# Ten probability tiles, transposes of maxima over a full ring, and value batches of four in the last slot

## The chip, the cores and the metric

The kernel runs on all eight cores of one Trainium2 chip. Two cores share one of four sequences. The time is the device time in microseconds of the slowest core. Three runs of the kernel before gave 241.07, 243.18 and 243.97 us; the median is 243.18 us.

## The reference

The reference is a two-layer model over x of 4 sequences, 1024 positions and 128 features, with a layer norm after each of four blocks:

```python
x = _layernorm(x + _L0_attn_ref(x, ...))   # 8 heads, 2 key groups, keys and values of rank 32
x = _layernorm(x + _L0_ffn_ref(x, rhs))    # rows and columns quantised to int8, one 128x128 product
x = _layernorm(x + _L1_attn_ref(x, ...))   # 16 heads of 8 features, rotary positions
x = _layernorm(x + _L1_ffn_ref(x, ...))    # 128 -> 512 -> 128, ternary weights, exact GELU
```

Both attentions are causal: scores, softmax along the keys, product with the values. The ternary weights come from each matrix's mean absolute value.

## The kernel before, in words

Positions are cut into eight tiles of 128, in four pairs. In layer 0 each core handles whole pairs (`c` = 0 to 3) for two key groups; in layer 1 it owns one tile of each pair, called a slot (`s` = 0 to 3), so that slot 3 has the most keys, eight tiles. This makes 12 groups of attention: 8 of layer 0 and 4 of layer 1, the last in four units of four heads.

For each group three chains run.

- **Maxima** (`max`): TensorE writes scores with queries along the partitions (line 770, tiles `ps_s`), and VectorE takes the maximum of each row (line 1206, or line 1203 with the causal mask added on the diagonal, whose unused sums go to `scratch`).
- **Exps** (`exp`): TensorE writes scores with keys along the partitions (line 786, two tiles `ps_st`); the negated maximum is in two extra rows of the query operand, so the score comes out shifted. ScalarE takes the exponential into a ring of probability tiles `probs` (line 818), and GpSimd zeroes the masked part of diagonal tiles (line 925).
- **Values** (`values`): TensorE multiplies the probability tiles of a batch with the values into `ps_acc` (lines 733 and 736 in layer 0, line 728 in layer 1). In layer 1 a key tile takes four heads' products side by side, each into 32 partitions. One batch there has two key tiles. ScalarE copies the finished sums (`take`, line 825), and an F round transposes them back (line 659).

The maxima reach the query operand through a fourth chain, for each of 15 batches of maxima: a `split` on VectorE (lines 1136 to 1138) reduces the pieces, copies, and subtracts, so that high and low part stand in `nms`; an X round on TensorE transposes them (line 655); ScalarE copies the result to `mrow` (line 806); two DMAs of SP's queue write it into the rows of the query operand (line 591).

Everything else is a *round*: a few matmuls into one of two tiles `ps_pt`, which ScalarE or VectorE then empties. Rounds K, Q, QD and V project the input, A, Y, QX, FF, XT, KS, QS and V1 carry a pair from layer 0 to the operands of layer 1, and A1, Z, XT3, H and O end layer 1. H and O are the last block for slots 0 to 2 together and for slot 3; H needs ScalarE's GELU table (`gelu`), and `exp_back` loads the table of exponentials again.

The order of each engine's work is written out ahead by a planner in the kernel's own Python (`engine_orders`, lines 262 to 370). It plays chains of steps against a clock for each engine: a step is ready when what it needs is done in the plan (`needs_of`), its costs stand in `COST`, and inputs count as landed at the times in `LANDS`. Among steps that are ready on an engine it takes the one of highest urgency: the longest path of costs behind it plus `BONUS`. Each engine executes its list strictly in that order, so a step whose input is late holds all that stands behind it. Three steps of the opening read the large weight pack `packB`: `abs` (line 872, ScalarE: sums of absolute weights, for the ternary scales), `rhs` (from line 1171, VectorE: quantised weights) and the WVO round (line 637).

Of the kernel before, what the change touches and what calls it, by code (L numbers as in the profile page):

```python
# [29 lines left out]
P = 128  # L30
# [13 lines left out]
UNITS1 = 4  # L44
# [81 lines left out]
ST_RING, S_RING, ACC_RING, PT_RING, PROBS_RING, MROW_RING = 2, 3, 1, 2, 7, 3  # L126
# [19 lines left out]
def mlp_slots(first):  # L146
# [7 lines left out]
LANDS = {"WQ": 4900, "K": 5000, "V": 8000, "WVO": 14000, "rhs": 14000, "abs": 14000, "QD": 5000, "Q": 5000}  # L154
# [3 lines left out]
    "WQ": (('pe', 800), ('dve', 200)), "K": (('pe', 860), ('act', 480), ('dve', 600)), "QD": (('pe', 870), ('act', 480), ('dve', 600)),  # L158
# [47 lines left out]
def needs_of(step):  # L206
# [15 lines left out]
    if kind == "max":  # L222
        out = [(("max", n - S_RING), 0)] if n >= S_RING else []
        if l == 0:
# [15 lines left out]
    if name == "split":  # L240
        return [(("max", batch_steps(arg)[-1]), 0)]
    if name == "H":
        return [p("gelu", arg[0])]
    if name == "gelu":
# [4 lines left out]
        "X": lambda: [p("split", arg)] + ([moved("X", arg - MROW_RING)] if arg >= MROW_RING else []),  # L249
# [12 lines left out]
def engine_orders():  # L262
# [133 lines left out]
def two_blocks(nc, xT_d, xr_d, packA_d, packB_d, rope_d, b2_d, qrows_d, krows_d, out_d):  # L396
    ctx = ExitStack()
    with ctx:
# [886 lines left out]
```

## Time and profile before

| | before |
|---|---|
| median of three runs | 243.18 us |
| profiled execution | 242.79 us |
| its span on the slowest core (core 1) | 240.8 us |
| spans of the eight cores | 237.5 to 240.8 us |
| busy: TensorE, VectorE, ScalarE, GpSimd | 218.0, 169.9, 123.1, 77.5 us |

The span is the time from the first to the last instruction of the program on one core; about 2 us of the execution lie around it. TensorE's busy time has matmuls that overlap, with modelled ends, so where two versions are compared the starts of matmuls say more than their durations. A group of rows below gives what one view of the profile answered; times are microseconds from the span's start unless marked as ns.

### The profile page before, as it was taken

The page shows a single profiled execution, that of the slowest core. Times are in us where ns is not written, and L with a number is a line of the kernel's source. Part 1 is how long each engine was busy: PE and PEld are TensorE (multiplying, and loading weights), DVE is VectorE, ACT ScalarE, POOL GpSimd, SP SyncE. Part 2 cuts the span into 40 slices and gives each one's busy share as a digit, 9 for nine tenths or more (in the row PEclk, how much of TensorE's full clock was granted, in tenths as well). Part 3 has the DMA queues.
Part 4 walks back from the last instruction along what each step waited for, and adds up shares of the span by engine and source line. Part 5 has one row for each costly group of instructions (what it writes and reads, how often), then busy time and mean ns, then how long its engine had stood idle before and what let it go on. Part 6 is the DMA issues. An engine that isn't in the chain of part 4 may idle for free.

```text
span 240.8 us, 4765 instructions; the slowest of 8 cores (237.5 to 240.8 us)
## 1 busy us (share of the span) xinstructions
PE 218.0 (91%) x1524; PEld 127.3 (53%) x1524; DVE 169.9 (71%) x571; ACT 123.1 (51%) x242; POOL 77.5 (32%) x131
## 2 busy tenths in 40 slices
PE   7984989999989899997999999998899999997752
PEld 2652646565456355653563367575455565643632
DVE  0485798989999999698897589997349877201321
ACT  2214533555443556175345645756556776788320
POOL 8200110112799754323523124255411110112131
PEclk9996799999999999999999999999679999998875
DMA  6994003330000003220331221000123000000000
GB/s 110 338 144 161 2 4 98 78 81 14 1 0 5 11 1 81 60 60 26 80 83 38 78 68 35 1 3 1 36 77 79 13 3 2 3 3 11 10 12 11
DMA packets 9783, 11.57 MB, mean 48 GB/s; under 512 B 2450, under 2 KB 7442, under 8 KB 9490
## 3 DMA queue, kind: packets, MB, share of 16 engines
q1 hardware_dynamic: 9664, 11.06, 18.2%
q0 software_dynamic: 96, 0.23, 0.7%
q8 instruction: 12, 0.20, 0.3%
q14 instruction: 11, 0.09, 0.1%
HBM read 4.59 MB, written 0.26 MB: 20 GB/s over the span
## 4 chain that ended last, share of the span: by engine, by line
PE 65%; DVE 10%; DMA 8%; POOL 7%; issue 5%; ACT 3%; POOLq 0%; DVEq 0%; ACTq 0%
PE ps_st L786 16%; PE ps_s L770 13%; PE ps_acc L728 10%; PE ps_acc L736 10%; DMA packB<-packB_in 6%; DVE scratch L1203 3%; PE ps_pt L711 2%; PE ps_pt L716 2%; PE ps_pt L659 2%; PE ps_pt L632 2%; DMA packA<-packA_in 1%; POOL tern L984 1%; POOL tern L986 1%; PE ps_acc L733 1%; PE ps_pt L689 1%
## 5 line engine op out<-in xcount | busy, mean ns | idle before, releaser
L818 ACT ACTIVATE probs<-ps_st 128x512 f32<-128x512 f32 x152 | 84.4, 595 | 46.7 <-PE ps_st L786 46.4
L1203 DVE CUSTOM_DVE_ANT_0 scratch<-ps_s,causal 128x256 f32<-128x256 f32 (+3 forms) x128 | 63.5, 518 | 10.1 <-PE ps_s L770 9.1
L925 POOL TENSOR_SCALAR_AFFINE_SELECT probs<-probs 128x512 f32<-128x512 f32 (+1 forms) x40 | 21.7, 546 | 104.3 <-ACT probs L818 103.8
L1206 DVE TENSOR_REDUCE mx<-ps_s 128x1 f32<-128x512 f32 x64 | 43.9, 686 | 8.4 <-PE ps_s L770 7.9
L786 PE MATMUL ps_st<-queries,KF 102*128 102x512 f32 x80 | 34.4, 463 | 1.6 <-ACT probs L818 1.5
L736 PE MATMUL ps_acc<-probs,V 128*64 128x512 f32 x128 | 34.5, 617 | 0.0
L770 PE MATMUL ps_s<-KT,queries 96*128 96x512 f32 (+2 forms) x96 | 33.0, 411 | 1.5 <-issue 0.6
L770 PE MATMUL ps_s<-KF,queries 100*128 100x512 f32 (+1 forms) x96 | 31.8, 386 | 0.0
L786 PE MATMUL ps_st<-queries,KT 98*128 98x512 f32 x72 | 27.3, 427 | 0.0
L728 PE MATMUL ps_acc<-probs,V 128*9 128x128 f32 x640 | 26.6, 287 | 0.0
L770 PEld LDWEIGHTS ps_s<-KT,queries 96*128 96x128 f32 x96 | 16.9, 194 | 10.4 <-DVE mx L1203 4.0
L728 PEld LDWEIGHTS ps_acc<-probs,V 128*9 128x9 f32 x640 | 14.0, 93 | 12.7 <-issue 10.5
L786 PEld LDWEIGHTS ps_st<-queries,KF 102*128 102x128 f32 x80 | 15.5, 198 | 9.8 <-ACT probs L818 7.3
L770 PEld LDWEIGHTS ps_s<-KF,queries 100*128 100x128 f32 x96 | 16.5, 189 | 7.3 <-issue 2.8
L786 PEld LDWEIGHTS ps_st<-queries,KT 98*128 98x128 f32 x72 | 12.5, 191 | 11.0 <-ACT probs L818 10.2
L825 ACT ACTIVATE OT<-ps_acc 128x512 f32<-128x512 f32 x12 | 7.2, 597 | 16.2 <-PE ps_acc L733 12.4
L949 POOL TENSOR_SCALAR var<-mv 128x2 f32<-128x2 f32 (+1 forms) x16 | 3.7, 232 | 36.2 <-DVE mv L1018 36.0
L1124 DVE TENSOR_TENSOR tern<-ps_pt,tern 128x128 f32<-128x128 f32 x4 | 1.2, 291 | 17.3 <-PE ps_pt L716 17.2
L736 PEld LDWEIGHTS ps_acc<-probs,V 128*64 128x64 f32 x128 | 6.3, 134 | 9.7 <-issue 7.4
L632 PE MATMUL ps_pt<-xT,QHLm 128*96 128x256 f32 x32 | 10.3, 453 | 0.7 <-DVE KT L1043 0.4
L950 POOL TENSOR_TENSOR rstd<-var,minus_half 128x2 f32<-128x2 f32 (+1 forms) x16 | 10.2, 640 | 1.3
L1203 DVE DVE_READ_ACCUMULATOR2_ANT mx<- 128x1 f32 x128 | 10.6, 83 | 0.0
(146 smaller groups left out, 277.5 us busy)
## 6 DMA issues: line engine op xcount, KB each, us to landing
queries<-QHLm SPq DMA_DIRECT2D x48, 64.0 KB, 2.0
queries<-QHL SPq DMA_DIRECT2D x24, 64.0 KB, 2.0
KF<-QHL SPq DMA_DIRECT2D x48, 32.0 KB, 1.9
packB<-packB_in SPq DMA_DIRECT2D x1, 1477.0 KB, 14.9
rope<-rope_in SPq DMA_DIRECT2D x1, 1024.0 KB, 18.1
xT<-xT_in SPq DMA_DIRECT2D x2, 256.0 KB, 6.3
xr<-xr_in SPq DMA_DIRECT2D x1, 512.0 KB, 16.0
packA<-packA_in SPq DMA_DIRECT2D x1, 368.0 KB, 3.3
```

What stands on the lines that cost most here:

```text
L632: last = pe.matmul(pt[0:SPLIT_ROWS, col(k, PAIR)], wq3[:, g, 2 * jp + k, :], xT[:, PAIR * c:PAIR * c + PAIR], start=True, stop=True)
L659: last = pe.transpose(pt[:, col(k)], OT[:, arg % 2, col(k)], ident[:, :])
L728: last = pe.matmul(acc[BLOCK * j:BLOCK * j + HD1 + 1, P * u:P * u + P], V1[:, i, HU * u + j, :], pr[:, P * j:P * j + P], start=(u == 0 and ...
L736: last = pe.matmul(acc[64 * u:64 * u + 64, :], V0[:, i, g, :], pr, start=(i == 0), stop=False, skip_group_check=True, tile_position=(0, 64 ...
L770: pe.matmul(ps_s[m % S_RING][:, 0:wide], q, k, start=True, stop=True).then_inc(s_full, 1)
L786: pe.matmul(out[:, :], k, q, start=True, stop=True).then_inc(st_full, 1)
L818: act.activation(probs[:, e % PROBS_RING, :], ps_st[e % ST_RING][:, :], ACT.Exp, scale=SCALE[GROUPS[E_STEPS[e][0]][0]]).then_inc(st_free, 1)
L825: act.activation(OT[:, G % 2, :], ps_acc[G % ACC_RING][:, :], ACT.Copy).then_inc(acc_free, 1)
L925: return pool.affine_select(out=view, in_=view, compare_op=ALU.is_ge, fill=0.0, base=0, pattern=[[0, heads], [1, P]], channel_multiplier=-1)
L950: pool.tensor_tensor(rstd[:, k, 0:tiles], var[:, k, 0:tiles], minus_half[:, 0:tiles], ALU.pow).then_inc(rstd_ready, 1)
L1203: dve.tensor_tensor_reduce(out=scratch[:, m % 2, 0:w], in0=src, in1=(causal0, causal1)[l][:, 512 - w:512], scale=1.0, scalar=LOWEST, op0=A ...
L1206: dve.reduce_max(dst, src, axis=AX.X).then_inc(s_free, 1)
```

## The change

- The ring of probability tiles has ten places, not seven.
- `nm`, `nms`, `mx` and `mrow` become rings of four places (`NM_RING`), and the X round transposes the whole ring, 128 columns, in place of the 8 to 32 columns of one batch. Each batch's rows then stand at their own partitions of `mrow`. GpSimd fills `nms` with zeros in the opening.
- A split makes two reductions, straight into `nm` and `nms`, in place of a reduction and a copy. It waits for the X round before it, because that round reads the whole ring.
- Value batches of slot 3 hold four key tiles, not two: eight batches, not sixteen.
- `scratch` is bfloat16.
- In the planner, packB's users are due at 19500 in place of 14000, two costs differ, urgencies differ for Z and `hi`, and a new table `EARLY` shifts the urgency of single steps: the first GELU block up by 20000, norm4 of slot 1 and the exps of group 10 slightly down. So all the written-out orders may differ.

```diff
-            cuts = [steps[k:k + 2] for k in range(0, len(steps), 2)]
+            w = 4 if c == 3 else 2
+            cuts = [steps[k:k + w] for k in range(0, len(steps), w)]
...
-ST_RING, S_RING, ACC_RING, PT_RING, PROBS_RING, MROW_RING = 2, 3, 1, 2, 7, 3
+ST_RING, S_RING, ACC_RING, PT_RING, PROBS_RING, NM_RING = 2, 3, 1, 2, 10, 4
...
-LANDS = {..., "WVO": 14000, "rhs": 14000, "abs": 14000, "QD": 5000, "Q": 5000}
+LANDS = {..., "WVO": 19500, "rhs": 19500, "abs": 19500, "QD": 5000, "Q": 5000}
-    "WQ": (('pe', 800), ('dve', 200)), ...
+    "WQ": (('pe', 720), ('dve', 200)), ...
-    ... "A1": (('pe', 110), ('act', 160)),
+    ... "A1": (('pe', 137), ('act', 160)),
...
+        k = batch_of(G, u)
+        out += [(("part", "split", k - NM_RING), 0)] if k >= NM_RING and n == batch_steps(k)[0] else []
...
-        return [(("max", batch_steps(arg)[-1]), 0)]
+        return [(("max", batch_steps(arg)[-1]), 0)] + ([r("X", arg - 1)] if arg else [])
...
-        return weight[step] + BONUS.get(step[1], 0) + (HOLDS if step[0] == "round" and n else 0)
+        if step[0] in ("exp", "values", "max"):
+            name = step[0]
+            of = (E_STEPS[step[1]] if name == "exp" else M_STEPS[step[1]] if name == "max" else E_STEPS[V_BATCHES[step[1]][0]])[0]
+        else:
+            name, of = step[1:] if len(step) > 2 else step
+        return weight[step] + BONUS.get(name, 0) + EARLY.get(f"{name} {of}", 0) + (HOLDS if step[0] == "round" and n else 0)
...
-BONUS: "Z": 5000, "hi": 40000
+BONUS: "Z": -100000, "hi": 0
+EARLY = {
+    "gelu 0": 20000, "norm4 1": -1000, "exp 10": -300,
+}
...
-        scratch = sb("scratch", [P, 2, 512])
-        warm = scratch[:, 0, 0:256].bitcast(BF16)
-        mx = sb("mx", [P, len(BATCHES), UNITS1 * HU, 2])
-        nm = sb("nm", [P, len(BATCHES), UNITS1 * HU])
-        nms = sb("nms", [P, len(BATCHES), 2 * UNITS1 * HU], F32R)
-        mrow = sb("mrow", [2 * UNITS1 * HU, MROW_RING, P], F32R)
+        scratch = sb("scratch", [P, 2, 512], BF16)
+        warm = scratch[:, 0, :]
+        mx = sb("mx", [P, NM_RING, UNITS1 * HU, 2])
+        nm = sb("nm", [P, NM_RING, UNITS1 * HU])
+        nms = sb("nms", [P, NM_RING, 2 * UNITS1 * HU], F32R)
+        mrow = sb("mrow", [NM_RING * 2 * UNITS1 * HU, P], F32R)
...
+        def row_of(k):
+            return 2 * UNITS1 * HU * (k % NM_RING)
...
-                    last = pe.transpose(pt[0:cols, 0:P], raw(nms[:, arg, 0:cols]), ident[:, :])
+                    last = pe.transpose(pt[:, 0:P], raw(nms[:, :, :]).rearrange("p r n -> p (r n)"), ident[:, :])
...
-                        if arg >= MROW_RING:
-                            act.wait_ge(max_in[arg - MROW_RING], 32)
-                        copy_out(name, arg, mrow[0:rows, arg % MROW_RING, :], pt[0:rows, 0:P])
+                        if arg >= NM_RING:
+                            act.wait_ge(max_in[arg - NM_RING], 32)
+                        part_of = slice(row_of(arg), row_of(arg) + rows)
+                        copy_out(name, arg, mrow[part_of, :], pt[part_of, 0:P])
...
+            pool.memset(raw(nms[:, :, :]), 0.0)
...
+                if k:
+                    dve.wait_ge(*full("X", k - 1))
+                else:
+                    dve.wait_ge(const_done, 1)
                 dve.wait_ge(s_free, steps_of[-1] + 1)
-                then(dve.tensor_reduce(nm[:, k, 0:cols], mx[:, k, 0:cols, 0:pieces], AX.X, ALU.max, negate=True))
-                then(dve.tensor_copy(nms[:, k, 0:cols], nm[:, k, 0:cols]))
-                dve.tensor_tensor(nms[:, k, cols:2 * cols], nm[:, k, 0:cols], raw(nms[:, k, 0:cols]), ALU.subtract).then_inc(batch_done, 1)
+                steps[0] += 1
+                dve.tensor_reduce(nm[:, r, 0:cols], mx[:, r, 0:cols, 0:pieces], AX.X, ALU.max, negate=True).then_inc(dve_chain, 1)
+                then(dve.tensor_reduce(nms[:, r, 0:cols], mx[:, r, 0:cols, 0:pieces], AX.X, ALU.max, negate=True))
+                dve.tensor_tensor(nms[:, r, cols:2 * cols], nm[:, r, 0:cols], raw(nms[:, r, 0:cols]), ALU.subtract).then_inc(batch_done, 1)
...
+                    if k >= NM_RING and m == batch_steps(k)[0]:
+                        dve.wait_ge(batch_done, k - NM_RING + 1)
```

## Rows read from the trace of the kernel before

**Rows 1.** Busy time per engine, core 1, 27 to 215 us; columns as headed.
```profile
core 1: us, PE busy (x) PEld busy (x) DVE busy (x) ACT busy (x) POOL busy (x), PEclk, DMA share, GB/s
27.00:215.00 188.00, 181.15 (x1359) 104.19 (x1358) 150.00 (x494) 105.21 (x207) 65.76 (x99) 0.98 0.14 36
```

**Rows 2.** Waits, ScalarE: who waited for whom, total us, times, longest.
```profile
ACT probs L818 <- PE ps_st L786: 46.4, 72, 2.5
...
ACT tern L872 <- DMA packB<-packB_in: 3.2, 1, 3.2
```

**Rows 3.** Order of time, core 1: start, length, instruction, [idle before it and its releaser].
```profile
19.04 0.63 ACT L872 ACTIVATE tern<-packB 128x512 f32<-128x512 f32 x1 [3.20 <-DMA packB<-packB_in]
...
21.62 0.38 PE L655 MATMUL ps_pt<-ident,nms 128*16 128x128 f32 x1 [3.07 <-DVE queries L1052]
...
22.80 2.02 PE L632 MATMUL ps_pt<-xT,QHLm 128*96 128x256 f32 x4
...
26.61 0.98 PE L786 MATMUL ps_st<-queries,KT 98*128 98x512 f32 x2
```

**Rows 4.** The page's slices: TensorE's granted clock, in tenths of full speed.
```profile
PEclk9996799999999999999999999999679999998875
```

**Rows 5.** Order of time, core 5, the same stretch.
```profile
16.68 0.63 ACT L872 ACTIVATE tern<-packB 128x512 f32<-128x512 f32 x1 [0.76 <-DMA packB<-packB_in]
...
20.45 1.10 PE L632 MATMUL ps_pt<-xT,QHLm 128*96 128x256 f32 x4 [0.33 <-DVE queries L1052]
...
23.41 0.73 PE L786 MATMUL ps_st<-queries,KT 98*128 98x512 f32 x2 [0.64 <-DMA queries<-mrow]
```

**Rows 6.** Line 674's matmuls, core 1, then core 5: durations, first and last start.
```profile
L674 PE MATMUL ps_pt<-ident_b,qb x8: 217/218/219, 62.5 to 152.5; 128*128 128x128 bf16 x8
...
L674 PE MATMUL ps_pt<-ident_b,qb x8: 216/218/219, 59.0 to 148.9; 128*128 128x128 bf16 x8
```

**Rows 7.** Spans and mean granted clock, two of the eight cores.
```profile
core 1: 240.8 us, clock 0.946
...
core 5: 237.5 us, clock 0.959
```

**Rows 8.** Order of time, TensorE's matmuls, core 1, 184 to 193 us.
```profile
184.58 0.40 PE L786 MATMUL ps_st<-queries,KF 102*128 102x512 f32 x1
184.82 0.28 PE L655 MATMUL ps_pt<-ident,nms 128*8 128x128 f32 x1
185.02 0.62 PE L728 MATMUL ps_acc<-probs,V 128*9 128x128 f32 x16
...
191.75 0.40 PE L770 MATMUL ps_s<-KF,queries 100*128 100x512 f32 x1
192.08 0.63 PE L728 MATMUL ps_acc<-probs,V 128*9 128x128 f32 x16
...
192.97 0.40 PE L770 MATMUL ps_s<-KF,queries 100*128 100x512 f32 x1
193.21 0.39 PE L786 MATMUL ps_st<-queries,KF 102*128 102x512 f32 x1
```

**Rows 9.** Order of time, ScalarE's exps in slot 3, core 1.
```profile
201.85 1.09 ACT L818 ACTIVATE probs<-ps_st 128x512 f32<-128x512 f32 x2 [0.59 <-PE ps_st L786]
...
211.09 1.09 ACT L818 ACTIVATE probs<-ps_st 128x512 f32<-128x512 f32 x2 [0.17 <-PE ps_st L786]
```

**Rows 10.** Order of time, core 1: the last value batch.
```profile
224.53 0.80 PE L728 MATMUL ps_acc<-probs,V 128*9 128x128 f32 x16
```

**Rows 11.** Groups by line and shape: count, busy us, mean ns, idle before.
```profile
L925 POOL TENSOR_SCALAR_AFFINE_SELECT probs<-probs 128x512 f32<-128x512 f32 x24 | 15.3, 637 | 45.3 <-ACT probs L818 45.0
...
L659 PEld LDWEIGHTS ps_pt<-ident,OT 128*128 128x128 f32 x48 | 5.6, 141 | 4.6 <-issue 3.0 <-DVE wsc L1060 0.8
...
L655 PEld LDWEIGHTS ps_pt<-ident,nms 128*8 128x8 f32 x4 | 0.3, 83 | 0.7 <-issue 0.7
```

**Rows 12.** Order of time, VectorE, core 1: a split.
```profile
204.66 0.16 DVE L1136 TENSOR_REDUCE nm<-mx 128x4 f32<-128x8 f32 x1
...
205.06 0.16 DVE L1138 TENSOR_TENSOR nms<-nm,nms 128x4 fp32r<-128x4 f32 x1
```

More of the change, by code:

```diff
@@ L153 @@
 CHAIN = {"exp": 600, "values": 500, "max": 700}
-LANDS = {"WQ": 4900, "K": 5000, "V": 8000, "WVO": 14000, "rhs": 14000, "abs": 14000, "QD": 5000, "Q": 5000}
+LANDS = {"WQ": 4900, "K": 5000, "V": 8000, "WVO": 19500, "rhs": 19500, "abs": 19500, "QD": 5000, "Q": 5000}
 DMA_TIME, DMA_ISSUE = 1800, 600
@@ L157 @@
 COST = {
-    "WQ": (('pe', 800), ('dve', 200)), "K": (('pe', 860), ('act', 480), ('dve', 600)), "QD": (('pe', 870), ('act', 480), ('dve', 600)),
+    "WQ": (('pe', 720), ('dve', 200)), "K": (('pe', 860), ('act', 480), ('dve', 600)), "QD": (('pe', 870), ('act', 480), ('dve', 600)),
     "V": (('pe', 1200), ('act', 480)), "WVO": (('pe', 590), ('dve', 330)), "RHS": (('pe', 60), ('dve', 195)),
@@ L248, in needs_of @@
         "Q": lambda: [r("WQ", arg)], "QD": lambda: [r("WQ", arg[0])], "RHS": lambda: [p("rhs")], "SUM": lambda: [p("abs")], "ternary": lambda: [r("SUM")],
-        "X": lambda: [p("split", arg)] + ([moved("X", arg - MROW_RING)] if arg >= MROW_RING else []),
+        "X": lambda: [p("split", arg)] + ([moved("X", arg - NM_RING)] if arg >= NM_RING else []),
         "F": lambda: [(("take", arg), 0)], "A": lambda: [r("F", KV0 * arg + 1)], "Y": lambda: [r("A", arg), r("WVO")], "norm1": lambda: [r("Y", arg)],
@@ L374 @@
 BONUS = {
[3 rows of a table removed]
+    "X": 200000, "F": 60000, "ternary": 5000, "XT": 5000, "Z": -100000, "split": 60000, "WVO": 10000, "abs": 5000, "V1": 5000,
+    "norm1": -20000, "KS": 20000, "A": 60000, "FF": 5000, "norm2": -5000, "Y": 9000, "V": 5000, "norm4": 200000, "norm3": 0, "lo": 200000,
+    "heads": -5000, "SUM": -5000, "gelu": 10000, "QX": 60000, "A1": 0, "XT3": 0, "own": -10000, "rot": 60000, "take": 20000, "Q": -8000,
+    "hi": 0,
+}
+EARLY = {
+    "gelu 0": 20000, "norm4 1": -1000, "exp 10": -300,
 }
@@ L585, in _ @@
                     for h in range(2):
-                        src = mrow[cols * h:cols * h + cols, arg % MROW_RING, :]
+                        src = mrow[row_of(arg) + cols * h:row_of(arg) + cols * h + cols, :]
                         if l == 0:
@@ L651, in fill @@
                 elif name == "X":
-                    G, u0, n = BATCHES[arg]
-                    cols = 2 * n * (2 * REP if GROUPS[G][0] == 0 else HU)
                     pe.wait_ge(batch_done, arg + 1)
-                    last = pe.transpose(pt[0:cols, 0:P], raw(nms[:, arg, 0:cols]), ident[:, :])
+                    last = pe.transpose(pt[:, 0:P], raw(nms[:, :, :]).rearrange("p r n -> p (r n)"), ident[:, :])
                 elif name == "F":
@@ L1134, in split_maxima @@
                 pieces = 1 + max(M_STEPS[m][4] for m in steps_of) // 512
+                r = k % NM_RING
+                if k:
+                    dve.wait_ge(*full("X", k - 1))
+                else:
+                    dve.wait_ge(const_done, 1)
                 dve.wait_ge(s_free, steps_of[-1] + 1)
-                then(dve.tensor_reduce(nm[:, k, 0:cols], mx[:, k, 0:cols, 0:pieces], AX.X, ALU.max, negate=True))
-                then(dve.tensor_copy(nms[:, k, 0:cols], nm[:, k, 0:cols]))
-                dve.tensor_tensor(nms[:, k, cols:2 * cols], nm[:, k, 0:cols], raw(nms[:, k, 0:cols]), ALU.subtract).then_inc(batch_done, 1)
+                steps[0] += 1
+                dve.tensor_reduce(nm[:, r, 0:cols], mx[:, r, 0:cols, 0:pieces], AX.X, ALU.max, negate=True).then_inc(dve_chain, 1)
+                then(dve.tensor_reduce(nms[:, r, 0:cols], mx[:, r, 0:cols, 0:pieces], AX.X, ALU.max, negate=True))
+                dve.tensor_tensor(nms[:, r, cols:2 * cols], nm[:, r, 0:cols], raw(nms[:, r, 0:cols]), ALU.subtract).then_inc(batch_done, 1)
             def part(name, arg):
@@ L1196, in _ @@
                     col = 2 * j + t if l == 0 else HU * (u - BATCHES[k][1]) + j
-                    dst, src = mx[:, k, col, k0 // 512:k0 // 512 + 1], ps_s[m % S_RING][:, 0:w]
+                    if k >= NM_RING and m == batch_steps(k)[0]:
+                        dve.wait_ge(batch_done, k - NM_RING + 1)
+                    dst, src = mx[:, k % NM_RING, col, k0 // 512:k0 // 512 + 1], ps_s[m % S_RING][:, 0:w]
                     diagonal = k0 + w == (P * (2 * c + t + 1) if l == 0 else PAIR * (c + 1))
```

5 rows, old and new, of tables (BONUS, COST) are left out of this document.

## The prediction

> **What bounds the kernel now.** I read the busy time of the long middle first, then the list of waits, then the order of time around the largest stall, on the slowest core and on one that doesn't have it, and last the spacing of TensorE's instructions in slot 3.
>
> From 27 to 215 us TensorE is busy 181.15 of 188 us, VectorE 150.0 and ScalarE 105.2 [rows 1]. TensorE is the engine to relieve there, with 6.9 us idle in all; VectorE comes close behind. The list of waits shows ScalarE held 46.4 us by score matmuls, and in no row by a value product [rows 2]: nothing waits for one of the seven probability tiles to come free.
>
> The largest single stall is early. ScalarE reaches the sums of absolute weights (line 872) at 15.83 us and waits 3.20 us for packB, which lands at 19.0; the copies of query rounds are queued behind it, VectorE and TensorE behind those, so that the first transpose of maxima starts after 3.07 us of an idle TensorE [rows 2, 3]. Behind the stall the granted clock drops, to a mean of 0.6 and 0.7 of full speed in the fourth and fifth of the page's forty slices [rows 4], so partly to 1.2 GHz: four matmuls of line 632 take 2.02 us. Core 5 is the experiment without the stall: packB landed there earlier, ScalarE waited 0.76 us, the same four matmuls took 1.10 us and the first score pair started at 23.41 us, where core 1 has it at 26.61 [rows 3, 5]. The lead stays: the quantised transposes of line 674 start at 62.5 and 152.5 us on core 1, at 59.0 and 148.9 on core 5 [rows 6], and the spans end 3.3 us apart [rows 7]. Work behind the stall is dense enough to carry an early loss to the end.
>
> In slot 3 a batch of two key tiles is dear. From the matmul at 191.75 to the one at 193.21, with a value batch and two matmuls of 512 columns between, 1.46 us pass; without a batch such matmuls follow each other at 0.24 us (192.97 to 193.21), so three steps are 0.72 and the batch costs 0.74 [rows 8]. Its 16 matmuls of 128 columns run four abreast, four steps of 0.11 each (what a lone transpose of 128 columns adds, below): 0.44. The other 0.30 is entering the narrow form (0.33 against 0.24 from the matmul before) and leaving it. Meanwhile ScalarE waits 0.6 us for TensorE before a pair of exps [rows 9]: TensorE paces the slot's first half.
>
> **The change, part by part.**
>
> *packB's due time, 14000 to 19500.* Three steps are moved in the written-out orders: the two sums on ScalarE (2 × 0.63, 1.3 us [rows 3]), the weight scales on VectorE (line 1171, eight short instructions), and the WVO round, which stands behind both anyway. No DMA moves, and SP and POOL get nothing new in front. The planner's clock runs behind the trace (due at 14000, reached at 15.83), so a due time of 19500 should come at about 21 us, behind the landing at 19.0. On every core the wait then goes, and the query copies and the first transpose of maxima run ahead of the sums. Worth on the slowest core: down to core 5's span, 240.8 − 237.5 = 3.3 us [rows 7]. Bounds: 2.0 us, if the moved sums find no cover and put their 1.3 us back on the path; 4.1, the 3.3 plus the 0.76 that core 5 loses too. What is late next is the row DMA of the first maxima, for which core 5's TensorE waited 0.64 us [rows 5]. The moved work falls where both engines wait for TensorE, which is its cover. I take **−3.3**.
>
> *Slot 3 in batches of four.* Sixteen batches become eight: eight entries and exits less, 8 × 0.30 = 2.4 us. About two of them lie in the slot's end, where ScalarE no longer waits so long (0.17 us at 211 us [rows 9]), so 6 × 0.30 = 1.8. Against it, the last batch stands behind the last probability tile and now holds two more tiles: 0.44 at full clock; I add 0.5. Nothing hides that, since the copy of the finished sums follows the last batch (at 224.53, 0.80 long [rows 10]). **−1.3**; bounds −2.4 and +0.9 (nothing saved, the two tiles at 1.2 GHz).
>
> *Transposes in full mode.* Fifteen X rounds load 128 columns instead of 8 to 32: 141 ns as in line 659, against 83 [rows 11]. Weight loads run under the matmul before; uncovered it is 15 × 0.06 = 0.9. What the narrow form costs now: with an X between score and value batch the two are 0.44 apart (184.58 to 185.02), without one 0.33 (191.75 to 192.08) [rows 8], so X costs 0.11 and shows no drain of its own. I take 0, bounds −0.5 (a third of the 0.11 saved on each) and +0.9. The Trainium skill (TensorE: Matmul & The Clock Gate, section on LDWEIGHTS) speaks against the change here: a load takes its columns over 1.2 GHz, an estimate of 107 against 7 ns, which would make this part +1.5 us and the sum 238.6. The trace agrees in sign, with 141 against 83.
>
> *Splits.* A copy between two waits becomes a second reduction with no wait ahead of it. Reduction to end of subtraction is 0.56 us now (204.66 to 205.22) [rows 12]; one hand-over of about 0.1 goes. 15 × 0.1 = 1.5 us of VectorE, of which I count a quarter, **−0.4**, since TensorE paces most stretches; bounds 0 and −1.5. The new wait for the X round before holds VectorE's later maxima if that round is late, but a whole batch of maxima lies between. The fill of nms on POOL stands in the opening, where the other engines wait for packA: nothing; without that cover it is one more fill like the others there, well under the 0.4.
>
> *Ten tiles, four rings, new urgencies.* No exp waits for a tile now [rows 2], so three more take no wait away by themselves; they let the planner put scores further ahead. Together with the changed urgencies (Z last, the first GELU block earlier, hi lower) this rewrites every engine's order, which I can't read from rows of before. Most that it could give is the idle of the middle, 6.9 us [rows 1]; as much could open anew. I take a tenth, **−0.7**, and ±3 as bounds.
>
> Sum, on the profiled execution, 242.79 us for a span of 240.8: 242.8 − 3.3 − 1.3 − 0.4 − 0.7 = **237.1 us**. That execution is 0.2% under the median of 243.18. A measurement of this kernel tells about 2% from no change: under 238.3 is faster, over 248.0 slower.
>
> **Rivals.**
>
> *The stall alone goes* (chance 0.26). Slot 3 turns out paced by the round trip score, exp, value product, and the longer last batch eats what is left; orders come out even. For it: ScalarE's wait shrinks to 0.17 us at 211 us. Against it: the 0.6 us at 202 us [rows 9]. 242.8 − 3.3 = 239.5 us, within 2%.
>
> *Drains at each narrow transpose* (0.06). If every X pays an entry and an exit as a value batch does, full mode gives 15 × 0.30 = 4.5 us more: 237.1 − 4.5 = 232.6. The 0.11 of an X without a gap speaks against it [rows 8]. The Trainium skill (TensorEngine Tiling, Key Properties) states that a change of tiling mode drains the engine; by that rule a narrow transpose between full matmuls would pay twice. The trace agrees for the value batches alone.
>
> *TensorE held by batches of four* (0.10), slower than before. A batch waits for the exp of its fourth tile (and, in every second batch, for POOL's mask) with all of TensorE's queue behind it. If the planner puts it right behind its own last score, TensorE stands for that exp, 0.55 us (half a pair [rows 9]), eight times: 4.4; and for a mask of 0.64 us four times [rows 11]: 2.6. Together 7.0, which swallows the batches' own gain: 242.8 − 3.3 − 0.4 + 7.0 = 246.1, and over 248.0 if the idle time lowers the granted clock in the slot as it did at 22.8 us [rows 3], which cost those four matmuls 0.9 us. It decides from 0.46 us of waiting per batch: eight times that is the 3.7 of stall and splits. Against it: a planner that counts the exp and fills the gap, and ten tiles for it to do so.
>
> **How the numbers follow.** Forecast 0.58, the stall alone 0.26, drains 0.06, held TensorE 0.10. The forecast's own range, with the bounds' half widths (1.0, 1.6, 0.7, 0.7, 3) put together by the root of their squares, 3.7, is 233.4 to 240.8. The range that I give is 233.0 to 241.0: it takes in the stall-alone case with an even order, leaves out most of the drains and the slower case and what lies outside the forecast's ends, together 2 in 10. Faster: two thirds of the forecast, 0.39, all of the drains, 0.06, and a third of the stall-alone case (under 238.3 with a better order), 0.09: 0.54. Slower: the half of the held case in which the clock falls, and 0.01 for an order worse than its bound: 0.06. The rest, 0.40, is within 2%.
>
> **What would show it.** Stall: no wait of line 872 for packB over 0.3 us, and line 674 first at 59 us or earlier on the slowest core; wrong if another wait stands between 16 and 24 us. Batches: eight groups of 32 matmuls in slot 3, at about 1.2 us from entry to the next score; wrong if TensorE's idle time ahead of them grows by over 0.3 us each. Transposes: the X matmul at the same 0.27 to 0.29, loads at 141 ns. Splits: 0.46 us. Order: idle of TensorE between the two anchor stretches not above 7 us. A new stall of over 3 us anywhere, or the first GELU block behind the last exp, would make the prediction wrong.

## The result, and the profile after

| | before | after |
|---|---|---|
| median of the runs | 242.66 us (19 runs) | 240.37 us (19 runs) |
| ratio after to before, 95% interval | | 0.9914 [0.989, 0.9938] |
| profiled execution | 242.79 us | 240.54 us |
| span on the slowest core | 240.8 us (core 1) | 238.6 us (core 7) |

The ratio compares fast runs alone (in a slow run the cores of a die show a lower granted clock), so it makes 2.1 us where the medians are 2.3 apart. The change gives 0.9%: real, but within 2%, where 237.1 us and a gain of over 2% had been forecast as likeliest. Time went out at one place and came in at two. Lines of the changed kernel from 655 on are 15 to 25 higher: 655 is 670, 674 is 689, 728 is 743, 786 is 801, 818 is 833, 872 is 888, 925 is 942, 1026 is 1043.

**Gone: the stall for packB.** Order of time, core 5 of the kernel after, ScalarE and then TensorE in the opening; the last row is core 1's:

```profile
20.65 0.59 ACT L854 ACTIVATE queries<-ps_pt 96x512 fp32r<-96x512 f32 x1 [1.69 <-PE ps_pt L648]
21.15 0.62 ACT L888 ACTIVATE tern<-packB 128x512 f32<-128x512 f32 x1
...
18.34 0.33 PE L670 MATMUL ps_pt<-ident,nms 128*128 128x128 f32 x1 [0.32 <-DVE queries L1069]
...
23.41 0.51 PE L801 MATMUL ps_st<-queries,KT 98*128 98x512 f32 x1 [0.99 <-DMA queries<-mrow]
...
23.50 0.51 PE L801 MATMUL ps_st<-queries,KT 98*128 98x512 f32 x1 [0.38 <-DMA queries<-mrow]
```

The sums of line 888 start without a wait, on core 5 and on the other seven, against 3.20 us on core 1 before [rows 3]. Core 1's first score pair starts at 23.50 us, 3.1 us earlier than before. The row DMA of the first maxima is late next: 0.99 us on core 5, where it was 0.64 before [rows 5].

**New: a stall at 59 us, on all eight cores.** The same core, TensorE, then GpSimd, then VectorE:

```profile
58.87 0.44 PE L663 MATMUL ps_pt<-rdiag,ones 128*128 128x128 f32 x2
61.89 1.52 PE L751 MATMUL ps_acc<-probs,V 128*64 128x512 f32 x4 [2.58 <-POOL probs L942]
...
56.20 1.29 POOL L1004 TENSOR_TENSOR tern<-tern 128x512 f32<-128x512 f32 x1
57.57 1.28 POOL L1006 TENSOR_TENSOR tern<-tern,packB 128x512 f32<-128x512 f32 x1
58.93 0.42 POOL L942 TENSOR_SCALAR_AFFINE_SELECT probs<-probs 128x256 f32<-128x256 f32 x1
59.31 1.26 POOL L1008 TENSOR_TENSOR packB<-packB,tern 128x512 f32<-128x512 f32 x1
60.75 0.99 POOL L942 TENSOR_SCALAR_AFFINE_SELECT probs<-probs 128x256 f32<-128x256 f32 x2 [0.17 <-POOL packB L1008]
...
57.59 1.83 DVE L1043 TENSOR_SCALAR x<-r,mv,rstd 128x128 f32<-128x128 f32 x2
59.91 0.69 DVE L1173 TENSOR_SCALAR sl<-sl 128x2 f32<-128x2 f32 x1
60.84 0.98 DVE L1176 TENSOR_SCALAR xq<-x,sl 128x128 f32<-128x128 f32 x2
```

A value batch waits 2.58 us for the last masks of its exps. The masks stand behind pieces of the second ternary matrix (lines 1003 to 1008), which the new order puts between them; in the order before they came later. VectorE's normalise and quantise of pair 0 run beside those pieces and are slow, an instruction of 128x2 elements at 0.69 us included. Behind the stall the granted clock falls (on core 5 its mean from 58 to 70 us is 0.86 of full speed, so partly 1.2 and not 2.4 GHz); the page's slices, of core 7, show a second 7 at 60 to 66 us, where the kernel before had none (its 6 and 7 at the start have become one 7) [rows 4]:

```profile
PEclk9999799999799999999999999999589999999955
```

**New: pauses in slot 3.** Core 5; TensorE's value batches of two in the kernel before, then TensorE and ScalarE in the kernel after:

```profile
205.35 0.63 PE L728 MATMUL ps_acc<-probs,V 128*9 128x128 f32 x16
...
206.60 0.62 PE L728 MATMUL ps_acc<-probs,V 128*9 128x128 f32 x16
...
208.06 0.62 PE L728 MATMUL ps_acc<-probs,V 128*9 128x128 f32 x16
```

```profile
200.27 1.06 PE L743 MATMUL ps_acc<-probs,V 128*9 128x128 f32 x32
201.26 0.73 PE L801 MATMUL ps_st<-queries,KF 102*128 102x512 f32 x2
202.51 0.99 PE L801 MATMUL ps_st<-queries,KF 102*128 102x512 f32 x2 [0.52 <-ACT probs L833]
203.42 1.06 PE L743 MATMUL ps_acc<-probs,V 128*9 128x128 f32 x32
204.41 0.73 PE L801 MATMUL ps_st<-queries,KF 102*128 102x512 f32 x2
...
201.85 1.08 ACT L833 ACTIVATE probs<-ps_st 128x512 f32<-128x512 f32 x2 [0.67 <-PE ps_st L801]
203.11 1.09 ACT L833 ACTIVATE probs<-ps_st 128x512 f32<-128x512 f32 x2 [0.17 <-PE ps_st L801]
205.01 0.60 ACT L833 ACTIVATE probs<-ps_st 128x512 f32<-128x512 f32 x1 [0.81 <-PE ps_st L801]
```

A batch of 32 matmuls takes 0.99 us from entry to the next score, less than forecast. But from batch to batch, four exps, 3.15 us pass (200.27 to 203.42), against 2.71 for the two batches of four exps before (205.35 to 208.06). While the batch runs, ScalarE empties the two score tiles and stands still; after it TensorE refills both in 0.73 us and stands still in turn, the third score waiting for an exp. All eight cores show it: from exp 127 to exp 143, start to start, the median core takes 13.89 us, against 12.82 before.

### The profile page after: what moved, and what is told of

It is laid out like the page before. It is cut to its first block, busy times and chain, and to the rows that moved or that the text cites. A ratio compares the mean times of both kernels' runs of the same rounds, so it can differ in the third digit from the quotient of the medians.

```text
span 238.6 us, 4788 instructions; the slowest of 8 cores (235.7 to 238.6 us)
## 1 busy us (share of the span) xinstructions
PE 215.7 (90%) x1524; PEld 128.2 (54%) x1524; DVE 168.1 (70%) x571; ACT 124.4 (52%) x242; POOL 77.4 (32%) x132
## 4 chain that ended last, share of the span: by engine, by line
PE 68%; DVE 11%; POOL 9%; issue 5%; ACT 4%; DMA 2%; SPq 0%; POOLq 0%; DVEq 0%; ACTq 0%
PE ps_st L801 15%; PE ps_s L785 14%; PE ps_acc L743 9%; PE ps_acc L751 9%; PE ps_pt L726 2%; DVE scratch L1228 2%; DMA queries<-mrow 2%; PE ps_st L757 2%; PE ps_pt L674 2%; PE ps_pt L637 2%; POOL probs L942 1%; POOL tern L1001 1%; POOL tern L1003 1%; ACT probs L833 1%; PE ps_pt L700 1%
## 5 line engine op out<-in xcount | busy, mean ns | idle before, releaser
L833 ACT ACTIVATE probs<-ps_st 128x512 f32<-128x512 f32 x152 | 85.4, 597 | 52.6 <-PE ps_st L801 52.0
L1228 DVE CUSTOM_DVE_ANT_0 scratch<-ps_s,causal 128x256 bf16<-128x256 f32 (+3 forms) x128 | 63.5, 518 | 9.6 <-PE ps_s L785 8.2
L751 PE MATMUL ps_acc<-probs,V 128*64 128x512 f32 x128 | 35.4, 632 | 2.6 <-POOL probs L942 2.6
L785 PE MATMUL ps_s<-KT,queries 96*128 96x512 f32 (+2 forms) x96 | 34.2, 420 | 1.1 <-issue 0.6
L743 PE MATMUL ps_acc<-probs,V 128*9 128x128 f32 x640 | 24.7, 283 | 0.4 <-POOL probs L942 0.4
L801 PEld LDWEIGHTS ps_st<-queries,KF 102*128 102x128 f32 x80 | 14.9, 197 | 11.6 <-ACT probs L833 9.1
L743 PEld LDWEIGHTS ps_acc<-probs,V 128*9 128x9 f32 x640 | 14.6, 92 | 10.3 <-issue 7.3
L801 PEld LDWEIGHTS ps_st<-queries,KT 98*128 98x128 f32 x72 | 13.2, 193 | 8.1 <-ACT probs L833 4.5
L992 POOL TENSOR_TENSOR QHLm<-QHL,packB 128x512 fp32r<-128x512 f32 x8 | 8.3, 1042 | 8.3 <-DMA queries<-QHLm 6.0
```

The costliest lines, as they stand in the source:

```text
L743: last = pe.matmul(acc[BLOCK * j:BLOCK * j + HD1 + 1, P * u:P * u + P], V1[:, i, HU * u + j, :], pr[:, P * j:P * j + P], start=(u == 0 and ...
L751: last = pe.matmul(acc[64 * u:64 * u + 64, :], V0[:, i, g, :], pr, start=(i == 0), stop=False, skip_group_check=True, tile_position=(0, 64 ...
L785: pe.matmul(ps_s[m % S_RING][:, 0:wide], q, k, start=True, stop=True).then_inc(s_full, 1)
L801: pe.matmul(out[:, :], k, q, start=True, stop=True).then_inc(st_full, 1)
L833: act.activation(probs[:, e % PROBS_RING, :], ps_st[e % ST_RING][:, :], ACT.Exp, scale=SCALE[GROUPS[E_STEPS[e][0]][0]]).then_inc(st_free, 1)
L992: then(pool.tensor_tensor(dst[:, :, :], src[:, s % 2, PAIR:].unsqueeze(1).to_broadcast([P, HU, P]), keep, ALU.mult))
```

## The experiments

Each ratio is that of the kernel's time to the kernel before, run on the same chip. Where two versions are compared, points are the difference of their ratios times 100; a point is 2.4 us.

**What the stall was worth by itself.** In the kernel before, only ScalarE's `abs` is moved.

```
+ORDER["act"].remove(("part", "abs", 0))
+ORDER["act"].insert(ORDER["act"].index(("round", "QD", (0, 1, 1))) + 1, ("part", "abs", 0))
```

> The kernel before with one edit: in ScalarE's order the sums of absolute weights stand behind the copy of QD (0, 1, 1), where the changed kernel has them; everything else in the old order. Theory A (the packB stall is worth what core 5 showed, and an early gain is carried to the end): the wait of line 872 is gone, exp 20 starts 2 to 3.4 us earlier (median core 62.3 us before), and the time falls by 2.4 to 3.3 us, ratio to before 0.986 to 0.990. Theory B (the early gain is absorbed on the way, by stretches that VectorE paces or by a later clock drop): exp 20 comes early all the same, but the time falls by under 1 us, ratio 0.996 to 1.000.

240.58 us, 0.9903 [0.9864, 0.9941]: one moved step gives as much as the whole change, 2.4 us, at theory A's lower end. Exp 20 starts at 59.9 us on the median core, 2.4 earlier. On core 1 the stall went; the row DMA is now waited for, 1.49 us, and the first score pair starts 3.5 us earlier than before:

```profile
23.11 0.73 PE L788 MATMUL ps_st<-queries,KT 98*128 98x512 f32 x2 [1.49 <-DMA queries<-mrow]
```

Core 1's span falls by 5.1 us (240.8 to 235.7). The time falls by less, since it is that of the slowest core: here core 7, with a span of 239.2 us in both profiles.

**The code without the order.** The changed kernel's rings, splits and full transposes, with batches of two and the planner of before, so that all five written orders are those of before.

```
-            w = 4 if c == 3 else 2
+            w = 2
...   # LANDS, costs, BONUS, urgency and the needs of splits, X and exps as before
```

> The changed kernel's code (ten probability tiles, rings of four, transposes of the whole ring, new splits) with every engine's order as before, batches of two in slot 3 as before. Theory A (the code parts by themselves are worth the 0.4 us of the splits, full mode nothing): ratio to before 0.996 to 1.000, packB stall as before, splits of 0.43 us, X rounds at the same spacing. Theory B (each narrow transpose paid a drain): 2 to 4.5 us less, ratio 0.981 to 0.992. If the full-mode weight loads are uncovered: ratio 1.002 to 1.004.

242.01 us, 0.9981 [0.9952, 1.001]: half a microsecond, or nothing.

**Narrow transposes again**, in the changed kernel:

```
-  last = pe.transpose(pt[:, 0:P], raw(nms[:, :, :]).rearrange("p r n -> p (r n)"), ident[:, :])
+  last = pe.transpose(pt[0:cols, 0:P], raw(nms[:, arg % NM_RING, 0:cols]), ident[:, :])
...
-  copy_out(name, arg, mrow[part_of, :], pt[part_of, 0:P])
+  copy_out(name, arg, mrow[part_of, :], pt[0:rows, 0:P])
```

> The changed kernel with the fifteen transposes of maxima narrow again (8 to 32 columns out of the batch's own place, not the whole 128), order and ring as they are. By the forecast the full transposes cost and save nothing: same as the changed kernel, 239.9 to 240.9 us, with 0.27 to 0.30 us for each transpose in both. Rival (the narrow form makes TensorE wait for its array to empty on both sides, 0.1 to 0.3 us each time): 241.5 to 244 us, and the next matmul after each starts 0.1 us or more later than in the changed kernel.

240.26 us, 0.9909 [0.9869, 0.9948], the changed kernel's own ratio. Groups by line and shape on core 5, with count, busy us and mean ns; the full form, then the narrow one:

```profile
L670 PEld LDWEIGHTS ps_pt<-ident,nms 128*128 128x128 f32 x15 | 2.1, 140 | 3.2 <-issue 2.3 <-DVE queries L1069 0.5
```

```profile
L672 PEld LDWEIGHTS ps_pt<-ident,nms 128*8 128x8 f32 x4 | 0.3, 84 | 0.5 <-issue 0.4
```

The load is dearer by 56 ns and hidden. Neither form shows a price in the time. The drains of the forecast's rival, 4.5 us, don't show; the forecast had named for them the rule of the Trainium skill (TensorEngine Tiling (Array Packing), Key Properties) that a change of tiling mode drains the engine. Nor do the 1.5 us of longer loads, its estimate from the Trainium skill (TensorE: Matmul & The Clock Gate, LDWEIGHTS), which had 107 against 7 ns; the loads measured here, 140 against 84 ns, decide.

**Batches of two in slot 3**, in the changed kernel (`w = 2`; the orders differ from exp 123 on):

> The changed kernel with value batches of two key tiles in slot 3 again; the orders are the same as in the changed kernel up to exp 123 and are planned anew from there. Theory A (with two score tiles, a batch of four starves ScalarE, and slot 3 is paced by score, exp, value product and back): exps 127 to 143 take 13 us or less in place of 13.9, and the time is the same as or up to 1 us under that of the changed kernel, ratio to before 0.987 to 0.992. Theory B (the entries and exits saved are worth the 1.3 us forecast): 1 to 2 us over the changed kernel, ratio 0.995 to 1.000.

239.19 us, 0.9837 [0.9798, 0.9875]: batches of four cost 0.8 points here, more than theory A had. In the two pairs below they cost 0.3 (0.9764 against 0.9736) and 0.1 (0.9692 against 0.9684), which the intervals don't tell from nothing. In none do they gain. Exps 127 to 143 take 13.09 us on the median core, against 13.89 with batches of four.

**A third score tile.** The maxima are done before exp 134 (`THREE`), so one of their PSUM tiles can hold scores.

```
+THREE = 134
...
+            return ps_st[e % ST_RING] if e < THREE else (ps_st[0], ps_st[1], ps_s[0])[(e - THREE) % 3]
...
+                        pe.wait_ge(st_free, e - (3 if e >= THREE + 2 else ST_RING) + 1)
```

> The changed kernel, order and batches of four as they are, with one edit: from exp 134 on, when all maxima are done, the scores go round three PSUM tiles and not two (the third is one of the three that the maxima had). Theory A (a batch of four makes slot 3 slower because TensorE cannot run more than two scores ahead, so the exps stand still during each batch): TensorE's waits for `probs` of line 833 between 198 and 209 us (0.52, 0.41, 0.17 us on core 5) go to under 0.15 us each, the exps' waits of 0.67 to 0.82 us fall to 0.4 or less, four exps take 2.5 to 2.8 us instead of 3.2, and the kernel gains 1.2 to 2 us: 238.4 to 239.2 us. Rival B (ScalarE's own work, exps and copies of rounds, sets 3.1 us or more per four exps): the waits move and the period stays, time 240.0 to 240.8. Rival C (the order of TensorE's list, with rounds between the scores, sets it): waits shrink by half, 239.6.

238.95 us, 0.9863 [0.9815, 0.9912], 0.5 points from the tile, though the interval overlaps that of the changed kernel. TensorE on core 5:

```profile
200.33 1.06 PE L749 MATMUL ps_acc<-probs,V 128*9 128x128 f32 x32
201.32 0.50 PE L809 MATMUL ps_st<-queries,KF 102*128 102x512 f32 x1
201.66 0.39 PE L809 MATMUL ps_s<-queries,KF 102*128 102x512 f32 x1
201.89 0.40 PE L809 MATMUL ps_st<-queries,KF 102*128 102x512 f32 x1
202.57 0.49 PE L809 MATMUL ps_st<-queries,KF 102*128 102x512 f32 x1 [0.29 <-ACT probs L841]
203.06 1.06 PE L749 MATMUL ps_acc<-probs,V 128*9 128x128 f32 x32
```

2.73 us from batch to batch instead of 3.15, and 3.04 to the next (206.10): the time of theory A, but the waits shrank only by half, as rival C had them. Exps 127 to 143 take 13.27 us on the median core. In the versions below the same numbers come again: with batches of four 13.89 us on two score tiles and 13.27 on three, with batches of two 13.09 on two and on three. So in this stretch the third tile gives back most of what batches of four cost, and batches of two don't need it.

**GpSimd's ternary pieces, moved a little.** In the changed kernel, pieces (1,1) to (1,3) go behind the masks of exps 17 to 19.

```
+LATE = [("part", "ternary", (1, n)) for n in (1, 2, 3)]
+ORDER["pool"] = [x for x in ORDER["pool"] if x not in LATE]
+AT = ORDER["pool"].index(("exp", 19)) + 1
+ORDER["pool"][AT:AT] = LATE
```

> The changed kernel with one edit: in GpSimd's order the last three ternary pieces of the second matrix stand behind the masks of exps 17 to 19, in the idle stretch of 7 us that GpSimd has after 62.8 us. Theory A (the gain from packB is given back at 60 us, where value products wait for masks behind ternary pieces, and at the slower clock behind it): TensorE's wait of 2.55 us for a mask shrinks under 0.8 us, exp 24 starts at 64 to 65.5 us on the median core in place of 67.8, and the time falls by a further 1.5 to 3 us, ratio to before 0.979 to 0.985. Theory B (the wait at 60 us only stands where VectorE would have held TensorE anyway): exp 28 and all later steps stay where they are, ratio 0.989 to 0.994 as for the changed kernel.

243.33 us, 1.0015 [0.9984, 1.0046]: both theories fell, and it is slower than the changed kernel. The wait for the mask is gone; a longer one stands behind it (core 5, TensorE, then GpSimd, then VectorE):

```profile
63.47 0.39 PE L693 MATMUL ps_pt<-ident_b,qb 128*128 128x128 bf16 x2 [3.47 <-DVE qr L1077]
...
59.00 1.26 POOL L1008 TENSOR_TENSOR tern<-tern 128x512 f32<-128x512 f32 x1
60.34 1.32 POOL L1010 TENSOR_TENSOR tern<-tern,packB 128x512 f32<-128x512 f32 x1
61.74 1.26 POOL L1012 TENSOR_TENSOR packB<-packB,tern 128x512 f32<-128x512 f32 x1
...
59.18 1.37 DVE L1180 TENSOR_SCALAR xq<-x,sl 128x128 f32<-128x128 f32 x2
60.58 1.24 DVE L1182 TENSOR_SCALAR xq<-xq 128x256 f32<-128x256 f32 x1
61.85 1.30 DVE L1183 TENSOR_SCALAR qb<-xq 128x256 bf16<-128x256 f32 x1
```

VectorE's last two end 0.15 us after one of GpSimd's: 61.82 behind 61.66, 63.15 behind 63.00.

**The pieces moved far**, to about 125 us, where VectorE has only maxima.

```
+for LATE, BEHIND in [((1, 3), ('part', 'heads', 2)), ((1, 2), ('part', 'heads', 2)), ((1, 1), ('part', 'heads', 2))]:
+    ORDER["pool"].remove(("part", "ternary", LATE))
+    ORDER["pool"].insert(ORDER["pool"].index(BEHIND) + 1, ("part", "ternary", LATE))
```

> The changed kernel with one edit: GpSimd's last three pieces of the second MLP matrix, (1,1) to (1,3), are taken out of the stretch of 54 to 62 us and put behind its `heads` step of pair 2 (about 128 us), where GpSimd stands idle for 4.4 us and VectorE has only maxima of scores to do. Theory A (at 58 to 62 us two things cost TensorE 2.5 us and then half clock: masks of exps 17 to 19 standing behind ternary pieces on GpSimd, and VectorE's normalise and quantise of pair 0, which are slowed while GpSimd works on those pieces; moving them only by four places, as the run before did, cured the first and not the second): the wait of the value batch at 60 us for `probs` of the mask is under 0.5 us, the pair of normalising instructions on line 1043 there takes 0.5 to 0.8 us and not 1.82, exp 28 starts at 71.5 us or earlier (73.7 in the changed kernel), and about 1.5 us of the time goes: 238.5 to 239.2 us. Rival B (VectorE's instructions there are slow for another reason, such as the masks or the exps): line 1043 stays at 1.3 us or more, exp 28 at 73 us or later, time 240 to 241. Rival C (what is gained at 60 us is given back before exp 50, since later stages are paced by something else): exp 28 at 71.5, exp 50 at 108.1 as now, time 240.4.

237.14 us, 0.9764 [0.9709, 0.9819], 1.5 points or 3.6 us under the changed kernel, more than twice theory A's 1.5. The median start of exp 28 over the cores is 69.4 us, against 73.7, and the lead of 4.3 stays to exp 143. On core 5, VectorE, then TensorE:

```profile
59.22 0.48 DVE L1179 TENSOR_SCALAR xq<-x,sl 128x128 f32<-128x128 f32 x2
59.74 0.29 DVE L1181 TENSOR_SCALAR xq<-xq 128x256 f32<-128x256 f32 x1
60.06 0.29 DVE L1182 TENSOR_SCALAR qb<-xq 128x256 bf16<-128x256 f32 x1
...
59.10 1.08 PE L754 MATMUL ps_acc<-probs,V 128*64 128x512 f32 x4
...
60.67 0.29 PE L692 MATMUL ps_pt<-ident_b,qb 128*128 128x128 bf16 x2
```

The three quantising lines that took 1.37, 1.24 and 1.30 us beside GpSimd take 0.48, 0.29 and 0.29 without it. Part of the 4.3 us is clock. Here the granted clock from 58 to 70 us is 1.00 on all cores; in the changed kernel it is so on core 2 alone and 0.72 or 0.86 on the others. From exp 20 to exp 28 it takes 10.7 us here, in the changed kernel 12.9 on core 2 and 14.2 to 15.7 on the others: about 2.2 us of stall, and 1.3 to 2.8 of lower clock behind it. What the late masks and the slow VectorE cost each by itself was not measured; with the masks alone cured, in the run before, nothing was gained.

**Together: far pieces with batches of two; far pieces, third tile and batches of four; the same with batches of two** (`THREE = 136` in the last).

> The changed kernel with batches of two in slot 3 (as the version that ran at 239.19 us) and the three ternary pieces behind `heads` of pair 2. If both costs stand by themselves and add up, the 1.5 us of the ternary pieces come on top: 237.2 to 238.2 us. If slot 3 or the stages before it are paced by something else, what is gained at 60 us is given back: 239.2 us, with the lead of 2 us at exp 28 gone by exp 107.

> The changed kernel with batches of four, three score tiles from exp 134 on and the three ternary pieces behind `heads` of pair 2. If both theories hold and the parts add up: 236.5 to 237.8 us, faster than the version with batches of two and the same ternary order, since a batch of 32 value matmuls takes TensorE 0.1 us less than two of 16. If three tiles do not help: 238.5 to 239.5 us.

> Batches of two in slot 3, three score tiles from exp 136 on and the three ternary pieces behind `heads` of pair 2: the version that ran at 234.90 us with its batches of four cut in two. Theory A (once three score tiles let the exps run on, a batch of four is worth what the forecast said, some 0.3 us for each of the five that stand in the stretch paced by TensorE, so batches were right and the tiles were missing): slower by 0.7 to 1.5 us, 235.6 to 236.4 us. Rival B (what gains is the third tile alone, whatever the batch): 234.5 to 235.3 us. Rival C (batches of two pass by their own interleaving and gain more from the tile): 233.5 to 234.4 us.

236.26 us, 0.9736 [0.9689, 0.9784]; 234.90 us, 0.9692 [0.9649, 0.9734]; 234.07 us, 0.9684 [0.9636, 0.9732]. All three came out lower than expected, since the far pieces had been counted at 1.5 us. Against the changed kernel far pieces and the third tile give 2.2 points together, 1.5 and 0.5 apart; far pieces and batches of two give 1.8, where apart they gave 1.5 and 0.8. The last is the best version found, 2.3% under the changed kernel by the ratios; in the range of rival C of its own expectation, but not told apart from batches of four.

**The landing time alone.** The kernel before, with its orders planned anew:

```
-LANDS = {..., "WVO": 14000, "rhs": 14000, "abs": 14000, ...}
+LANDS = {..., "WVO": 19500, "rhs": 19500, "abs": 19500, ...}
```

> The kernel before with one edit: the planner's landing time of the second packed tensor is 19.5 us as in the changed kernel (14.0 before) and the four orders are planned anew; seven probability tiles, batches of two, narrow transposes, splits as before. Theory A (the landing time is what took the stall out, and the new order brings no other wait): ScalarE's wait of line 872 is under 0.3 us and the time is that of the version in which only `abs` was moved, 240.0 to 241.0 us. Rival B (each new plan brings a new wait of its own, since the planner has no cost for GpSimd's work slowing VectorE): 241.5 to 243 us with a new TensorE wait of over 1 us between 50 and 80 us. Rival C: better than moving `abs` alone, 238.5 to 239.9 us.

246.68 us, 1.018 [1.0136, 1.0224]: slower than before, beyond rival B's range. The stall for packB is gone, and core 7 shows what came:

```profile
81.96 1.08 PE L736 MATMUL ps_acc<-probs,V 128*64 128x512 f32 x4 [2.90 <-POOL probs L925]
...
79.84 1.27 POOL L989 TENSOR_TENSOR tern<-tern,packB 128x512 f32<-128x512 f32 x1
81.18 0.64 POOL L925 TENSOR_SCALAR_AFFINE_SELECT probs<-probs 128x512 f32<-128x512 f32 x1
...
170.93 0.45 PE L704 MATMUL ps_pt<-ident,tern 128*128 128x128 f32 x1 [2.51 <-DVE tern L1026]
```

A mask behind a ternary piece again, at another place, and later a wait of 2.51 us for a normalise. By the exps, most is lost around the second: on the median core exp 95 starts at 161.0 us, 3.4 earlier than before, and exp 107 at 182.3, 4.0 later. The right landing time gave a worse order.

**The kernel before with both moves**, `abs` as above and the four pieces of the second matrix behind `heads` of pair 2:

> The kernel before with two moves in its written order and nothing else: `abs` behind QD(0,1,1) on ScalarE (alone: 240.58 us), and GpSimd's four pieces of the second MLP matrix from 67 to 80 us to behind its `heads` step of pair 2. Theory A (GpSimd's pieces cost the kernel before too: its statistics stand behind them at 65 us, and VectorE's normalise at 66 and 76 us took 1.48 and 0.59 beside them): TensorE's waits of 1.20 us at 67.7 and 0.59 us at 79.7 shrink, time 239.0 to 240.0. Rival B (in that order the pieces lie where nothing waits for long): 240.2 to 241.0, and the 3 to 4 us by which the changed kernel with its ternary pieces moved is faster (237.14) come from its ten tiles and the order planned with them.

239.84 us, 0.9894 [0.986, 0.9928]. The time lies in theory A's range, but its ratio only 0.1 points under that of `abs` alone, and on core 5 the wait at 67 us is still 1.19 us: more rival B than A. The 1.6 points from here to 0.9736 are the new order's and the code's. Core 5, between 62 and 120 us: TensorE is busy 54.66 us here and 57.48 with the new order, far pieces and batches of two. The largest single wait of it here, TensorE, VectorE and GpSimd:

```profile
108.21 0.27 PE L679 MATMUL ps_pt<-ident_b,qb 128*128 128x128 bf16 x2 [1.36 <-DVE qb L1161]
...
104.12 1.91 DVE L1031 TENSOR_SCALAR x<-r,mv,rstd 128x128 f32<-128x128 f32 x2
...
103.80 2.16 POOL L980 TENSOR_TENSOR QHLm<-QHL,packB 128x512 fp32r<-128x512 f32 x2
```

In the new order with the far pieces the same normalise takes 0.60 us and the wait is gone:

```profile
104.65 0.60 DVE L1046 TENSOR_SCALAR x<-r,mv,rstd 128x128 f32<-128x128 f32 x2
```

**Seven tiles under the order planned for ten** (`PROBS_RING = 7` behind the planner), with batches of two, then with batches of four and the third tile:

> The version that ran at 236.26 us (batches of two, ternary pieces behind `heads` of pair 2) with seven probability tiles where it had ten, all orders as planned with ten. Theory A (the gain is the order's; in it at most six scored tiles stand before their value products until slot 3, and up to eight for a few exps there, so the missing tiles make ScalarE wait only there): 236.0 to 237.2 us, exp 95 at 158.7 us as with ten. Rival B (ten tiles let the exps run ahead on the chip by more than the written order shows): exps before 100 start later by over 0.5 us, 237.5 to 239.5 us.

> The version that ran at 234.90 us (batches of four in slot 3, three score tiles, ternary pieces behind `heads` of pair 2) with seven probability tiles where it had ten, all orders as planned with ten. Theory A (a batch of four frees its tiles four at a time, so with seven tiles the exps of slot 3 wait for it): new waits of ScalarE's exps for the value batch in slot 3, 0.5 to 1 us for each of the six batches there, 236.5 to 240 us. Rival B (the third score tile and the pace of TensorE keep the exps behind anyway): 234.5 to 235.8 us.

237.89 us, 0.9792 [0.9743, 0.9842], against 0.9736; and 235.99 us, 0.9726 [0.969, 0.9762], against 0.9692. Three tiles are worth 0.3 to 0.6 points, which the intervals don't settle. Median starts of exps agree within 0.2 us up to exp 95 (158.9 against 158.7 us). ScalarE's waits of the first version on core 5:

```profile
ACT probs L837 <- PE ps_acc L747: 4.3, 5, 1.2
```

All five lie in slot 3, where exps 127 to 143 take 14.34 us instead of 13.09. The time is in rival B's range, but its mechanism, late exps before 100, is not there. So before slot 3 the gain is the order's, which seven tiles would have carried, and in slot 3 its batches of two use more than seven. With batches of four one exp waits for a value batch on core 5, 0.84 us, nothing like the 0.5 to 1 us a batch that theory A had: rival B's picture, 0.2 us above its range.

## Why the prediction was wrong, point by point

One chain of versions gives the parts in ratios to the kernel before: both moves in the old order 0.9894, the new order and code with far pieces 0.9736, batches of four 0.9764, the ternary pieces where the change puts them 0.9914. In us of 242.7: −2.6, −3.8, +0.7, +3.6. Each part is a difference of two ratios and uncertain by 1 to 2 us, an estimate from their intervals, so that the +0.7 is not told from nothing. The step that failed is the price of slot 3's batches, with 2.0 of the 3.3 us by which the forecast missed; the stall was sized too large, and the order's term hid two larger ones.

- *The stall, −3.3.* The mechanism was right: `abs` waits on no core. The size was too large: 2.4 by itself, 2.6 with the pieces. The spans of cores 1 and 5 [rows 7] were taken as the price. Core 1 did gain that much and more, 5.1 us; but another core is then the slowest, and the time is the slowest core's.
- *Batches of four, −1.3.* No gain in any pair: 0 to +1.9. The step that failed is eight entries saved, each at 0.30. TensorE did save time on them (0.99 us a batch, less than forecast), but the step priced TensorE alone; what the slot showed is 16 exps in 13.89 us with batches of four and 13.09 with batches of two. ScalarE's wait ahead of its exps [rows 9] was read as proof that TensorE paces the slot; it was also the sign that only two score tiles lie between the engines, so that a longer batch lengthens the same wait; the third tile, 13.27 us, bears this out. The rival of a TensorE held by its batch put the wait at the batch's own entry; it came two scores behind it, 0.4 to 0.5 us, and was a part of its 7 us. Only the last batch waits at its entry on core 5, 0.42 us for a mask.
- *Full transposes, 0.* Right: 288 ns a matmul, 140 ns a load, hidden.
- *Splits, −0.4.* The duration was right; the gain stays within the 0.5 us of the code, not measured by itself. Core 5, VectorE, 0.42 us from the first start to the last end:

```profile
198.27 0.16 DVE L1159 TENSOR_REDUCE nm<-mx 128x4 f32<-128x8 f32 x1
198.35 0.15 DVE L1160 TENSOR_REDUCE nms<-mx 128x4 fp32r<-128x8 f32 x1
198.53 0.16 DVE L1161 TENSOR_TENSOR nms<-nm,nms 128x4 fp32r<-128x4 f32 x1
```

- *Ten tiles and the order, −0.7 with ±3 as bounds.* The net, about 0, lies inside the bounds; it hides two terms that each exceed them, −3.8 (with the code) and +3.6. The step named the idle of the middle as all that could be won or lost, without the question of which engine's list moves where. Tiles were not the reason before slot 3, as argued; in slot 3 three of them are worth 0.3 to 0.6 points, not settled.
- *What would show it.* The wait of line 872 went as stated; the first matmul of the quantised transposes starts at 64.8 us on core 1 and at 65.7 on core 7, the slowest, where 59 or earlier was asked for, since the new stall stands ahead of it. The idle of the middle is 7.3 us on core 1 (27 to 215 us: busy 180.69) and 6.4 on core 7, about the 7 that were allowed, and so decides nothing. A new stall of over 3 us was named as a sign of failure: the one that came is 2.6 us of waiting with a lower clock behind it, and cost 3.6. The first GELU block does stand ahead of the last exps.
- *The rivals.* The stall alone, 239.5 us, came nearest to 240.4. Its slot 3, paced by the round trip of score and exp, is what exps 127 to 143 show; its even order holds only in the sum. That the time came no further from the forecast is luck: −3.8 and +3.6 nearly cancel, and no step had foreseen either.

Of the 3.3 us between 237.1 and 240.4 the batches make 2.0 by the chain (+0.7 against −1.3), the stall 0.7 and order, splits and code together 0.9 (−0.2 against −1.1). That makes 3.6: the chain goes by ratios, with 2.1 us for the change where the medians give 2.3, and the forecast started from 242.8 and not 242.7.

## What to carry to other kernels

Count the tiles between two engines before making a batch longer: the producer must be able to run ahead for as long as the batch lasts, or the consumer pays what the batch saves. When a planner writes the order, read where each small producer (here a mask of 0.4 us) lands behind long fillers, and place the fillers by hand where neither a mask nor the engine that shares their port waits. A better input to a planner is no better order: look at the new waits before the new time.

## What the runs showed of the hardware

VectorE's TENSOR_SCALAR instructions on SBUF operands stood still while GpSimd worked on SBUF: 1.24 us against 0.29 for 128x256 elements, 0.69 against 0.17 for 128x2. They ended 0.03 to 0.15 us behind a GpSimd instruction, which speaks for a wait and not for a slower rate. Not every instruction did: a reduction of 128x256 elements in SBUF kept its 0.42 us beside such a piece (core 5 of the changed kernel, 59.46 us), and maxima that read PSUM kept 0.69 us (core 5 with far pieces, 125.5 to 130 us). The Trainium skill (SBUF — State Buffer, section Who interferes with whom) says that the two engines share a pair of ports, and that where VectorE's instruction uses it too, the one that issues first holds it until it is done; these rows agree. The price is in no planner cost. Three misplaced pieces in GpSimd's list, with the masks behind them and the lower clock that followed, cost the kernel 3.6 us.
